# One softplus buffer, four 8-bit staging tiles and a second place for the last block's transposed activations in an eight-core attention-plus-FFN kernel

**Profiler page.** One profiled execution on the slowest core, in us unless ns is written; L12 is line 12 of the kernel. 1 busy time (PEld: TensorE's weight loads), 2 busy tenths in 40 slices (PEclk: granted clock), 3 DMA queues, 4 the chain that ended last, 5 costly groups with the idle time before them and its releaser, 6 DMA issues.

```text
span 1579.6 us, 24175 instructions; the slowest of 8 cores (1563.3 to 1579.6 us)
## 1 busy us (share of the span) xinstructions
PE 1379.6 (87%) x7996; PEld 707.2 (45%) x7996; DVE 861.4 (55%) x1475; ACT 655.6 (42%) x1082; POOL 191.3 (12%) x225
## 2 busy tenths in 40 slices
PE   3677999787789887778878699999999999999997
PEld 1233444354445554445545444444444444444443
DVE  2455556356665666666676444555554555555542
ACT  2564322467678876767775231111111111111111
POOL 1000000011111111112112111111101111110110
PEclk9898999889999999988999999999999999999999
DMA  8997999526666556676662763223223333333312
GB/s 155 213 213 168 247 260 289 134 59 194 182 203 209 177 157 184 184 183 184 190 185 84 242 191 73 70 56 70 65 69 74 74 74 74 74 74 74 65 43 47
DMA packets 193691, 219.70 MB, mean 139 GB/s; under 512 B 125856, under 2 KB 146336, under 8 KB 192416
## 3 DMA queue, kind: packets, MB, share of 16 engines
q1 hardware_dynamic: 187664, 197.18, 47.9%
q0 software_dynamic: 5904, 20.97, 5.7%
HBM read 167.78 MB, written 29.36 MB: 125 GB/s over the span
## 4 chain that ended last, share of the span: by engine, by line
PE 57%; DMA 19%; DVE 12%; issue 7%; ACT 3%; SPq 2%; DVEq 0%; POOL 0%; ACTq 0%; POOLq 0%
PE ps L263 56%; DMA gu_s<-stB 7%; DMA wd_s<-stB 3%; DMA xin<-xp 3%; DMA stg<-wgT 3%; DVE STf L297 2%; DMA stg<-wuT 1%; DVE stB L458 1%; DMA wf<-wfT 1%; DVE b_w L297 1%; PE ps L268 1%; DMA xin<-xr 1%; SPq L308 1%; DVE b_qt L297 1%; SPq L304 1%
## 5 line engine op out<-in xcount | busy, mean ns | idle before, releaser
L263 PE MATMUL ps<-wgu,xnTb 128*128 128x512 fp8e4 x2048 | 447.7, 380 | 0.2 <-DMA wgu<-gu_s 0.2
L263 PEld LDWEIGHTS ps<-wgu,xnTb 128*128 128x128 bf16 x2048 | 200.8, 98 | 242.7 <-issue 3.4
L280 ACT ACTIVATE sg<-ps,ccol 128x512 f32<-128x512 f32 x128 | 86.1, 685 | 437.9 <-PE ps L263 436.7
L263 PE MATMUL ps<-wd,qT 128*128 128x512 fp8e4 x1024 | 225.0, 381 | 8.3 <-DMA qT<-qb 8.3
L283 DVE TENSOR_TENSOR gu<-ps,sg 128x512 f32<-128x512 f32 x128 | 88.4, 691 | 190.8 <-PE ps L263 179.3
L263 PEld LDWEIGHTS ps<-wd,qT 128*128 128x128 bf16 x1024 | 100.4, 98 | 130.5 <-issue 10.7
L458 DVE TENSOR_SCALAR stB<-stg 128x1024 fp8e4<-128x1024 f32 x96 | 67.1, 699 | 136.6 <-DMA gu_s<-stB 71.5
L280 ACT ACTIVATE stg<-stg,wsc 128x1024 f32<-128x1024 f32 x96 | 109.6, 1143 | 41.3 <-DMA stg<-wuT 17.0
L416 DVE TENSOR_REDUCE part<-stg 128x1 f32<-128x1024 f32 x64 | 77.7, 1218 | 50.5 <-DMA stg<-wgT 24.9
L263 PE MATMUL ps<-wf,xnTa 128*128 128x512 bf16 x256 | 69.9, 436 | 36.4 <-DMA wf<-wfT 25.5
L301 POOL CAST b_s<-STf 128x512 bf16<-128x512 f32 x64 | 42.7, 670 | 476.3 <-DVE STf L297 440.8
(11 more groups left out here) (137 smaller groups left out, 1963.3 us busy)
## 6 DMA issues: line engine op xcount, KB each, us to landing
stg<-wgT SPq DMA_DIRECT2D x64, 512.0 KB, 5.7
stg<-wuT SPq DMA_DIRECT2D x64, 512.0 KB, 5.7
stg<-wdT SPq DMA_DIRECT2D x64, 512.0 KB, 4.7
xin<-xr SPq DMA_DIRECT2D x32, 512.0 KB, 4.4
xin<-xp SPq DMA_DIRECT2D x16, 512.0 KB, 6.2
gu_s<-stB SPq DMA_DIRECT2D x64, 128.0 KB, 5.1
at_s<-b_wo SPq DMA_DIRECT2D x32, 256.0 KB, 2.1
wgu<-gu_s POOLq DMA_DIRECT2D x8, 1024.0 KB, 18.3
```

The source lines that it names most:

```text
L263: return pe(lambda e: e.matmul(out=out, lhsT=lhsT, rhs=rhs, start=start, stop=stop, skip_group_check=True), *toks, mark=mark)
L280: return sc(lambda e: e.activation(out=out, in_=in_, func=func, **kw), *toks)
```

**Starting point.**

- time, median of 3 runs: 1584.09 us (1582.63 to 1586.8)
- profiled execution: time, span: 1581.18 us, 1579.6 us
- spans of the 8 cores: 1563.3 to 1579.6 us
- PE busy: 1379.6 us (87%)
- DVE busy: 861.4 us (55%)
- ACT busy: 655.6 us (42%)
- POOL busy: 191.3 us (12%)

**Reference program.**

```python
xn = layernorm(x)                      # x: [4, 4096, 1024]
# attention: q, k, v = silu(xn @ W.T); f = log_sigmoid(xn @ Wf.T) / 8; s = 1 - exp(f)
#   a gated recurrence over time, twice (4 heads of 256):
#   S = S * exp(f) + k (x) s;  ok = q . S;  p = softmax(ok)
#   R = R * exp(f) + s (x) v;  o = silu(p . R)
#   attn = (o / rms(o) * g_w) @ Wo.T
# ffn: weights quantized to -1, 0, 1 by their mean absolute value, rows to 8 bits by their maximum
#   h = silu(bitlinear(xn, w_gate)) * bitlinear(xn, w_up)      # 4096 wide
#   ffn = bitlinear(h, w_down)
out = x + attn + ffn
```

**Modification.** The own stage keeps one `b_sp` instead of two. In the 4096 bytes per partition that come free lie two more `stB` tiles; from the start of the own stage on, the clips go round four tiles, each with a semaphore of its own. The last block's transposed products get a place of their own, in the part of the gate/up weights that slice 0 no longer needs, and the down product of the last block but one is moved from the middle of the last block to behind the last block's quantization in the program.

```diff
-        for n in (["x0", "x1", "t0", "t1", "st0", "st1", "st2", "st3", "qs0", "qs1",
+        for n in (["x0", "x1", "t0", "t1", "st0", "st1", "st2", "st3", "qs0", "qs1", "qs2", "qs3",
...
-        b_sp = [bt("b_sp%d" % i, 1024, F32R) for i in range(2)]
+        b_sp = bt("b_sp", 1024, F32R)
+        stB23 = [bt("stB%d" % i, 1024, FP8) for i in (2, 3)]
+        bc[0] += 2048
...
-        stB = [at("stB%d" % i, 1024, FP8, ST0 + 16384 + i * 1024) for i in range(2)]
+        stB = [at("stB%d" % i, 1024, FP8, ST0 + 16384 + i * 1024) for i in range(2)] + stB23
...
-        qT = at("qT", 4096, BF16, X0 + 45056)
+        qTs = [at("qT", 4096, BF16, X0 + 45056), at("qTl", 4096, BF16, W0)]
...
-        stB_tok = [None] * 2
+        stB_tok = [None] * 4
...
         def quant_b(m, j, k, t):
 
             b = k % 4
-            q = bgn["q"] % 2
+            nb = 4 if own_on else 2
+            q = bgn["q"] % nb
...
         clips = []
+        own_on = []
...
         bg_on[0] = "sc"
+        own_on.append(A2_done)
+        stB_tok[2] = stB_tok[3] = A2_done
...
-            s = c % 2
-            d["sp%d" % h] = act(b_sp[s][:, hsl(h)], b_e[h], AF.Ln, t,
-                                U.get(("sp", s, h)), U.get(("spp", s)), bias=1.0)
+            d["sp%d" % h] = act(b_sp[:, hsl(h)], b_e[h], AF.Ln, t,
+                                U.get(("sp", h)), U.get("spp"), bias=1.0)
...
-            U[("spp", s)] = p
+            U["spp"] = p
...
-            e1 = act(b_e[h], b_sp[s][:, hsl(h)], AF.Exp, d["sp%d" % h], scale=-0.125)
-            U[("sp", s, h)] = e1
+            e1 = act(b_e[h], b_sp[:, hsl(h)], AF.Exp, d["sp%d" % h], scale=-0.125)
+            U[("sp", h)] = e1
...
-                t = dmaT("q%d" % i, v3(qT[:, q], 8), v3(qb[:, q], 8), t, V.get("qT"))
+                t = dmaT("q%d" % i, v3(qTs[b == NO - 1][:, q], 8), v3(qb[:, q], 8), t,
+                         gu_end if b == NO - 1 else V.get("qT"))
...
         def down(b):
             d = C[b]
             s = b % 2
+            qT = qTs[b == NO - 1]
...
-                    down(b - 1)
+                    if b < NO - 1:
+                        down(b - 1)
                     if b + 1 < NO:
                         prep_xa(b + 1)
+                if sl == 0:
+                    gu_end = ("pe", pe.n)
             if b < NO:
                 gu_quant(b)
+            if b >= NO - 1:
+                down(b - 1)
```

More of the change, by code:

```diff
@@ L742, in F_ @@
             bk.put(t)
-            s = c % 2
-            d["sp%d" % h] = act(b_sp[s][:, hsl(h)], b_e[h], AF.Ln, t,
-                                U.get(("sp", s, h)), U.get(("spp", s)), bias=1.0)
+            d["sp%d" % h] = act(b_sp[:, hsl(h)], b_e[h], AF.Ln, t,
+                                U.get(("sp", h)), U.get("spp"), bias=1.0)
         def GS_pe(c, h):
             d = B[c]
-            s = c % 2
-            spv = b_sp[s][:, hsl(h)]
+            spv = b_sp[:, hsl(h)]
             g = RP.take()
@@ L764, in dc_pe @@
             for j in range(8):
-                p = mm(m.ap[:, 2 * j:2 * j + 2], b_sp[s][:, j * 128:(j + 1) * 128], ones2,
+                p = mm(m.ap[:, 2 * j:2 * j + 2], b_sp[:, j * 128:(j + 1) * 128], ones2,
                        True, True, m.freed, c2, d["sp0"], d["sp1"], mark=(j == 7))
             d["pm"] = p
-            U[("spp", s)] = p
+            U["spp"] = p
         def dc_el(c):
```

**Effect.** Faster: a run takes 3.3% less time than it did.

The changed kernel takes 1531.36 us (median of 4 runs, 1530.6 to 1537.25) against 1584.56 us for the kernel before in the same comparison (4 runs, 1582.63 to 1586.8): a ratio of 0.9672, 95% interval 0.9644 to 0.9699. About 53 us are gone. In a few executions of the kernels compared further down the cores of one die had a lower granted clock and took longer (three tiles: 1657 us at 0.87 there, 1526 us at 0.97), and the times given leave those out.

What follows compares the result with a forecast made beforehand. The prediction took the own stage to be bound by a chain through VectorE with the 8-bit tile's store as a link; 47 us there plus 9.5 us at the end, 56 us off 1584, gave about 1527 us, range 1510 to 1550 us.

Steps and rivals of the forecast that it cites:

- the end: At the last down product, the moved 14 us product fills TensorE's 8.35 us gap; about 9.5 us go.
- The price of the store waits: Own stage: clip steps of 38.9 and 38.2 us against 31.9 us without clips, 65 us too much.
- The remainder: Own steps with clips: 1.4 us a step stays for clips, as much again at times for late loads, some 18 us.
- The own stage's gain: Own stage: four tiles take the store off VectorE's chain, which gives about 47 us.
- The single softplus buffer: Own stage: one buffer should cost nothing, its last readers mid-step, its next writer at the following step's start.
- The way to the other side: `stg` loads come late, ScalarE waits 0.8 us more at each of 92 quantizations, about 1600 us; slower 0.02.

**Why the prediction was right, and where its terms were off.**

**The main cause.** The changed kernel is faster by about 53 us (1531.36 against 1584.56 us) because VectorE, which runs its instructions in program order, no longer stands at a clip until the store of an 8-bit tile has landed. With two tiles put back and the rest of the change kept, the own stage took 542.1 us at the median of the cores, as in the kernel before (541.6), against 497.9 us with four tiles, and the kernel 1569.94 us. The second, smaller cause is the end: with the moved down product put back alone, the part behind the own stage took 703.0 us, as before, against 691.4 us. The two make 43.7 and 11.6 us. By medians over the cores the part ahead of the own stage was 2.8 us longer in the profiled execution of the changed kernel (327.8 against 325.0); the kernels of the experiments lie between 323.9 and 327.4 there, so this is scatter.

**The price of the store waits was read from the period, and that was right.** VectorE's waits for stores summed to 103 us on the profiled core. The prediction did not take them for the gain, but compared steps with clips (38.9 and 38.2 us) with steps that hold sums and hardly a clip (31.9 us), and set 65 us as the most there was to gain. 43.7 us came. Three tiles instead of four show how far apart the two readings are: 46.8 us of waits stayed and the stage was no longer than with 5.9 us of waits (496.7 and 497.9 us). The last 41 us of waits for stores were worth nothing: with the fourth tile VectorE stood about as long in the own stage (131.3 us against 133.3), only for other things, above all for ScalarE's scaling of the `stg` tile.

**What the prediction did not see: where the cost stood on TensorE.** It named no wait of TensorE for VectorE in the own stage. In the kernel before, TensorE waited 37.5 us for `b_at`, which VectorE makes behind those clips; in the changed kernel that wait is nearly gone, and a part of it comes back at another product, which waits for `b_qt` (TensorE's waits from 325 to 840 us, slowest core; us in total, times, longest; two rows of before, two of the changed kernel):

```profile
PE ps L263 <- DVE b_at L283: 37.5, 10, 4.4
PE ps L268 <- DVE b_qt L297: 24.0, 14, 3.3
...
PE ps L270 <- DVE b_qt L299: 41.2, 15, 4.3
PE ps L265 <- DVE b_at L285: 1.3, 3, 0.5
```

At the median of the cores, over the own stage, the first fell from 36.0 us to nothing and the second rose from 25.6 to 36.1 us; all in all TensorE's idle time fell from 100.0 to 69.5 us. The rest of the 43.7 us, about a third, is TensorE's busy time, 443.4 us before and 428.2 us now for the same 3697 matmuls. The granted clock of the stage was 0.94 before, 0.96 now, and with two tiles put back 0.94 again, with 440.9 us busy. The period of a step holds this part too, a sum of waits does not. Whether the clock makes all of it is not shown.

**The remainder was sized about right, but its split was wrong.** The prediction left 1.4 us a step for the clips' own time on VectorE and a little for late loads, 18 us in all, above steps with sums. Measured at the median of the cores, against the 31.7 us that a step with sums took before, the ten steps with clips still cost (34.0 - 31.7) x 3 + (33.1 - 31.7) x 7 = 17 us. (The steps with sums became some 0.4 us longer themselves, 32.2 us, which the prediction did not have; against those it is 12 us.) With the clip cut to 32 columns, some 43 us of VectorE work less, only 4.5 us of the stage went. So the clip is worth about 0.45 us a step, not 1.4. The rest is somewhere else: TensorE's wait for `b_qt`, for one, did not fall with it (36.6 us, 36.1 with the whole clip). What makes it stays open. The own stage's gain, forecast 47 us, came out 3 us smaller mainly because the excess was smaller, 61.5 us by medians over the cores instead of the 65 us of the one slowest core.

**The single softplus buffer costs nothing**, as forecast: it was still there in the kernel with two tiles put back, whose own stage was as long as that of the kernel before.

**The end was sized 2 us too low.** The prediction took an 8.35 us gap in front of the last down product and 1.4 us of the slower product behind it, from one core, and called that 9.5 us. That core was one of the mild ones: in the kernel before the last product took 15.27 to 16.90 us on the eight cores, 15.36 us on this one. With the down product put back, it took 16.80 us instead of 13.98 on the slowest core, behind a gap of 8.44 us: 11.3 us. The slow start is the granted clock: 1.00 ahead of the gap, 0.58 in the first 6.8 us behind it, so a mixture of TensorE's two levels, 1.2 and 2.4 GHz, and 1.00 again after that. The Trainium skill, page "TensorE: Matmul & The Clock Gate", section "Part 1: The HAM clock gate", says that idling halves the engine's clock and that activity gives it back; the trace agrees, with those numbers.

So the total is closer than its terms: the own stage gave 3 us less than forecast, the end 2 us more, and the scatter ahead of the own stage took 3 us off.

**The way to the other side did not come.** It was that the `stg` loads, packed closer with the stores, land so late that ScalarE waits more than was won. They do land later, at a median of 6.6, 6.2 and 5.3 us for the three weights against 5.7, 5.7 and 4.7, by the pages. But ScalarE's waits for them fell, from 41.7 to 29.1 us between 300 and 900 us of the slowest cores: by the program a load is issued when the clip frees its `stg` tile, so a clip that is not held up also lets the load start sooner. The changed kernel's rows (waits from 300 to 900 us):

```profile
ACT stg L282 <- DMA stg<-wuT: 12.8, 9, 3.1
...
ACT stg L282 <- DMA stg<-wgT: 9.7, 8, 2.2
...
ACT stg L282 <- DMA stg<-wdT: 6.6, 7, 2.0
```

**What to carry to other kernels.**

When an in-order engine waits for the store of a staging tile, compare the period of the steps that have the wait with that of steps that lack it: here that difference was 61.5 us and the sum of the waits 105.8 us, where 43.7 us came. Count how many tiles cover one store; here a third tile already gave all of the own stage's gain, and with the fourth the engine waited as long, but for something else. Look also at what is issued into the queue just ahead of a store that somebody waits for. At the end of a kernel, keep independent matmul work to fill the conversion chain in front of the last product: here that took the gap and the slow start behind it, 11.6 us together.

**What the runs showed of the hardware.**

The slow start behind the gap of 8.4 us varied from core to core: in the kernel before the last product of 64 matmuls took 15.27 to 16.90 us on the eight cores, with the down product put back 15.28 to 16.85, and on every core 13.98 us without a gap. A price for it read from one core is low by up to 1.6 us.

Removing waits also changed how fast TensorE ran: in the own stage the same 3697 matmuls kept it busy 443.4 us at a granted clock of 0.94 in the kernel before, and 428.2 us at 0.96 in the changed one.

The store that VectorE waited for was slow in part because of where it stood in the queue. With two tiles and a 512 KB load issued right ahead of each 128 KB store, the store landed 5.0 us after its issue at the median; issued ahead of the load it landed in 3.7 us (3.4 to 4.0 on the eight cores, 4.8 to 5.1 before the swap), and the own stage took 516.6 us instead of 542.1, with no more tiles. With four tiles stores landed later still, 5.8 us, and nobody waited for most of them. The Trainium skill, page "DMA: Bandwidth & Descriptors", section "Queues, rings and completion order", says that on each DMA engine descriptors are consumed in ring order; the 1.3 us agree with it, and the 3.7 us that are left are not explained by it.
